# Reordering small jobs around softmax normalisation in a fused cross-attention and feed-forward kernel: key rotation, reciprocal, diagonal, sum's bank, output split

## The chip, the cores and the metric

The kernel runs on one core of a Trainium2 chip. The metric is the device time of one execution in microseconds (us). Three runs of the kernel before gave 943.3 us as the median (941.39 to 945.1).

## The reference

The inputs are `x` (4 batches, 512 tokens, width 256) and a context `ctx` (4 batches, 1024 tokens). All values are fp32. Cut to what matters:

```python
ln = layer_norm(_layernorm(x), gamma_l, beta_l); xn = layer_norm(ctx, gamma_x, beta_x)
q   = (ln @ Wq) * 64 ** -0.5                      # 8 heads of 64
k_x, v_x = split(xn @ Wkv);  k_l, v_l = split(ln @ Wkv)
k   = concat([rope(k_x), k_l]);  v = concat([v_x, v_l])   # 1536 keys
out = softmax(q @ k.T) @ v                        # per batch and head
x   = x + out @ Wo
x   = x + ffn(_layernorm(x))      # gated, weights and activations quantised
```

## The kernel before

The attention part is 16 steps, `n = 4 b + p`: batch `b`, and a pair `p` of heads, one head on each half of the 128 partitions. A step goes over 12 tiles of 128 keys, in three groups `g` of four. For each tile TensorE computes transposed scores T(kt) for 512 queries and both heads (L478): three products of fp32r parts that rebuild fp32 accuracy, and a fourth that subtracts the row maxima by multiplying ones with a diagonal matrix `down`. ScalarE writes exp of it into `prob` (`weigh`, L577). TensorE multiplies `prob` with V (`values`, L490), and GpSimd adds the probabilities up in `acc` (L925). At the end of a step the job SUM (L444) adds over the partitions, which gives the softmax denominators.

The row maxima that a step subtracts are found one step ahead: between the T's of step n TensorE computes plain scores of step n + 1 (MAX, written M0 to M11 here, L457), and VectorE reduces each to a maximum (L753). In a group TensorE's order is T, T, M, T, M, T, M, M (group 1: T4, T5, M4, T6, M5, T7, M6, M7), then the group's jobs from `phase_jobs(n, g)`, then the four `values`. After M11 VectorE forms the negated maxima (L758) and eight small products that write one half of the diagonal (L763); ScalarE writes the other half (`descend`, L625).

The jobs are: K (a third of the next keys; the thirds 0 and 1 are rotated), Q, V (projections, two tiles each), LN (transposes of the next batch's normalised tokens, only in steps with p = 2), WO (output projection of the step before), WT and YT (transposes for the feed-forward part, in the last steps). A rotated K goes a long way: ScalarE copies it (`kraw`, L555), SyncE's queue swaps its halves by DMA, GpSimd multiplies by the sines (L906), VectorE multiplies by the cosines (L727) and adds (`turned`, L745), which gives `kh`; GpSimd then makes the low part `kl` (L909, L911).

PSUM has a ring of three slots of two banks, an `O` bank and one single bank `J0`. `place()` deals the slots out in TensorE's order: each T and M takes a slot, two jobs share one, and whoever takes a slot waits until what was in it three turns earlier has been read (T by its exponential, M by its maximum). One job of each of the groups 1 and 2 (`single`: before the change the first of the list) goes to `J0` instead, and so does SUM. So in group 2 K(n + 2, 0) is in `J0`, and SUM waits until VectorE has read it.

Each engine has its queue in the order in which the program is written:

- VectorE, each group: the maxima; the jobs' own work; in group 0 `norm_out(n - 1)` (reciprocal L770, product L773); `stats` of the next batch at (p, g) = (0, 1), (0, 2), (1, 0); block scales, weight rounding and `token_stats` in the late steps; `turned`; in group 0 last `low_out(n - 1)` (L777).
- ScalarE, each group: four `weigh`; the jobs' copies; in group 0 `high_out(n - 1)` (L588), which waits for `norm_out`; `y_rows` (L605) in steps 14 and 15; `normalise` in steps with p = 1. At the end of a step `take_out` (L582) copies `O`.
- `high_out` and `low_out` split the normalised output into two fp32r parts, `oh` and `ol`, which WO multiplies (L373). LN's low part on VectorE is L711.

The step after the attention, the feed-forward part, runs from about 761 us on and has its own code.

Of the kernel before, what the change touches and what calls it, by code (L numbers as in the profile page):

```python
# [15 lines left out]
ALU = mybir.AluOpType  # L16
# [7 lines left out]
QT = NQ // 128  # L24
# [20 lines left out]
def phase_jobs(n, g):  # L45

    b, p = divmod(n, PAIRS)
    more = b + 1 < B
    out = []
    if g == 0:  # L50
        if n + 1 < STEPS:
            out += [("K", n + 1, 1), ("K", n + 1, 2)]
        if p == 0:
            out += [("V", b, 0, 4), ("V", b, 0, 5)] if n else []
        elif p == 1:
            out += [("V", b, 1, 2)]
        elif p == 2:
            out += [("V", b, 1, 5)] + [("LN", b + 1, 0, 0)] * more
        else:
            out += [("V", b + 1, 0, 0)] * more  # L60
    elif g == 1:
        if n:
            out += [("WO", n - 1, 0), ("WO", n - 1, 1)]
        if p == 0:
            out += [("V", b, 1, 0)]
        elif p == 1:
            out += [("V", b, 1, 3)]
        elif more:
            out += [("LN", b + 1, 0, 1), ("LN", b + 1, 1, 0), ("LN", b + 1, 1, 1)] if p == 2 else \
                [("V", b + 1, 0, 1), ("V", b + 1, 0, 2)]  # L70
    else:
        if n + 2 < STEPS:
            out += [("K", n + 2, 0), ("Q", n + 2)]
        if p == 0:
            out += [("V", b, 1, 1)]
        elif p == 1:
            out += [("V", b, 1, 4)]
        elif more:
            out += [("LN", b + 1, 2, 0), ("LN", b + 1, 2, 1)] if p == 2 else [("V", b + 1, 0, 3)]
    if n == STEPS - 1:  # L80
        out += [("YT", g, kt) for kt in range(DK)]
    weights = {(14, 1): [(0, 0), (0, 1)], (14, 2): [(0, 2), (0, 3), (1, 0), (1, 1)], (15, 0): [(1, 2), (1, 3), (2, 0)],
               (15, 1): [(2, 1)], (15, 2): [(2, 2), (2, 3)]}
    return [("WT", i, j) for i, j in weights.get((n, g), [])] + out if n == STEPS - 1 else \
        out + [("WT", i, j) for i, j in weights.get((n, g), [])]
# [24 lines left out]
def place():  # L110

    content, index, turn, bank, count, used = [], {}, {}, {}, {}, [0] * 7

    def whole(k):
        turn[k] = len(content)
        content.append([k])

    def job(k, at, r=None):  # L120
        index[k], bank[k], turn[k], count[k] = len(index), at, r, used[at]
        used[at] += 1

    def jobs(ks, single):
        half = 0
        for k in ks:
            if k == single:
                job(k, 0)
                continue
            if half == 0:  # L130
                content.append([])
            r = len(content) - 1
            content[r].append(k)
            job(k, 1 + 2 * (r % 3) + half, r)
            half ^= 1

    for k in FIRST:
        if k[0] == "MAX":
            whole(k)
        elif k in BESIDE:  # L140
            r = turn[BESIDE[k]]
            content[r].append(k)
            job(k, 2 + 2 * (r % 3), r)
        elif k[0] != "TURN":
            jobs([k], k if k in SINGLE else None)
    for n in range(STEPS):
        for g in range(GROUPS):
            for i in range(GT):
                whole(("T", n, GT * g + i))
                for u in phase_maxima(n, g).get(i, []):  # L150
                    whole(("MAX", n + 1, u))
            ks = phase_jobs(n, g)
            jobs(ks, ks[0] if g and ks and (n, g) != (STEPS - 1, GROUPS - 1) else None)
        job(("SUM", n), 0)
    jobs([("WO", STEPS - 1, i) for i in range(2)], None)
    return content, index, turn, bank, count
# [53 lines left out]
def build_attention(nc, shared, x, ctx_in, g_x, b_x, g_l, b_l, Wq, Wkv, Wo, Wg, Wu, Wd, cos, sin, eye):  # L210
    wgh, wgl, wdh, wdl, xs, fb, ident, early = shared
    with ExitStack() as st:
# [309 lines left out]
        def _(act):  # L522
# [47 lines left out]
            def weigh(n, kt):  # L570
                t = KT * n + kt
                wait(act, t_ready, t + 1)
                wait(act, pv_done, t - NP + 1)
                wait(act, add_done, t - NP + 1)
                if n and kt == NP - 1:
                    wait_ready(act, ("SUM", n - 1))
                nc.scalar.activation(prob[t % NP], ring[TURN["T", n, kt] % 3][:, :], ACT.Exp).then_inc(exp_done, 1)  # L577
# [6 lines left out]
            def high_out(n):  # L584
                wait(act, norm_done, n + 1)
                if n:
                    wait_ready(act, ("WO", n - 1, 1))
                nc.scalar.activation(oh[:, :], osum[:, :], ACT.Copy).then_inc(oh_done, 1)  # L588
# [68 lines left out]
            for n in range(STEPS):  # L657
                for g in range(GROUPS):
                    for i in range(GT):
                        weigh(n, GT * g + i)  # L660
                    for i, k in enumerate(phase_jobs(n, g)):
                        job(k)
                        if g == 2 and i == 0 and n + 1 < STEPS:
                            descend(n + 1)
                    if g == 0 and n:
                        high_out(n - 1)
                    for b in Y_ROWS.get((n, g), ()):
                        y_rows(b)
                    b, p = divmod(n, PAIRS)
                    if p == 1 and b + 1 < B:  # L670
                        normalise(b + 1, LN_ORDER[g])
                if n < STEPS - 1:
                    take_out(n)
# [4 lines left out]
        def _(dve):  # L678
# [68 lines left out]
            def maximum(n, u):  # L747
                c, qt = keys_of(n, u), u % QT
                M = ring[TURN["MAX", n, u] % 3]
                wait(dve, m_ready, KT * n + u + 1)  # L750
                if u == 0:
                    wait(dve, nm_done, n)
                dve.tensor_reduce(mx[:, :, qt, c], M[:, :].rearrange("p (h k) -> p h k", h=2), AX.X, ALU.max).then_inc(max_done, 1)  # L753
                if u == KT - 1:
                    wait(dve, max_done, KT * (n + 1))
                    for h in range(2):
                        wait(dve, down_done[h], n)
                    dve.tensor_reduce(nm[:, :, :], mx[:, :, :, :], AX.X, ALU.max, negate=True).then_inc(nm_done, 1)  # L758
                    wait(dve, nm_done, n + 1)
                    for half in range(2):  # L760
                        s = slice(64 * half, 64 * half + 64)
                        for qt in range(QT):
                            ins = dve.tensor_scalar(down[n % 2][64:128, qt * 128 + 64 * half:][:, 0:64], ident[s, s],  # L763
                                                    nm[s, 1, qt:qt + 1], None, ALU.mult)
                    ins.then_inc(down_done[1], 1)

            def norm_out(n):
# [42 lines left out]
            def token_stats(i):  # L810
                k = ("WO", QT * i + 3, 1)
                wait_done(dve, k)
                wait(dve, ts_done, i)

                def link(ins):
                    ins.then_inc(ts_step, 1)
                    wait(dve, ts_step, i + 1)
                    dve.memset(carry[:, 0:1], 0.0)

                ts.gather(dve, xs, QT * i, QT * (i + 1), link).then_inc(ts_done, 1)  # L820
# [19 lines left out]
            for n in range(STEPS):  # L840
                b, p = divmod(n, PAIRS)
                for g in range(GROUPS):
                    for i in range(GT):
                        for u in phase_maxima(n, g).get(i, []):
                            maximum(n + 1, u)
                    jobs = phase_jobs(n, g)
                    for k in jobs:
                        job(k)
                    if g == 0 and n:
                        norm_out(n - 1)  # L850
                    if b + 1 < B and (p, g) in STATS_AT:
                        stats(b + 1, STATS_AT[p, g])
                    if (n, g) in W_SCALE:
                        block_scales(W_SCALE[n, g])
                    if (n, g) in W_ROUND:
                        round_weights(W_ROUND[n, g])
                    if (n, g) in TOKEN_STATS:
                        token_stats(TOKEN_STATS[n, g])
                    for k in jobs:
                        if k[0] == "K" and k[2] < 2:  # L860
                            turned(k[1], k[2])
                    if g == 0 and n:
                        low_out(n - 1)
            norm_halves()
            for i in range(2):
                job(("WO", STEPS - 1, i))
# [549 lines left out]
```

## Time and profile before

| | us |
|---|---|
| median of 3 runs | 943.3 (941.39 to 945.1) |
| the profiled execution | 948.82 |
| its span, first to last instruction | 946.9 |
| TensorE busy | 821.4 (87%) |
| VectorE busy | 709.9 (75%) |
| GpSimd busy | 590.9 (62%) |
| ScalarE busy | 484.6 (51%) |
| mean granted TensorE clock | 0.945 of full |

The profile's view of waits sums, for each kind of instruction, the time that its engine stood idle just before it, and names what ended the wait. The timeline lists instructions in order of time with the same idle time in brackets. Names are those of buffers: `ring` is a PSUM ring slot, `J` is `J0`, `mx` the maxima, `prob` and `xs` the exponentials, `toks`, `rot`, `kcos`, `early` and `wgl` are buffers that are used again for other things.

### The profile page before, as it was taken

What the parts mean: (1) busy time and instruction counts of PE and PEld (TensorE: products, weight loads), DVE (VectorE), ACT (ScalarE), POOL (GpSimd) and SP (SyncE); (2) the same over time, 40 slices, a digit from 0 to 9 for tenths busy, and PEclk for the clock granted to TensorE, in tenths of its full rate; (3) what the DMA queues carried; (4) which work ended last, traced back from release to release, by engine and by line L of the source; (5) the groups of instructions that cost most, each with busy time, mean ns of one, the idle gap of its engine ahead of it and who ended that gap; (6) DMA issues with size and microseconds to landing.
All of it is one profiled execution on the core that took longest, in us unless ns stands there. A gap on an engine that the chain in (4) does not pass through costs nothing. (4 is left out here: it accounts for less than half of the span.)

```text
span 946.9 us, 13023 instructions
## 1 busy us (share of the span) xinstructions
PE 821.4 (87%) x4779; PEld 531.6 (56%) x4779; DVE 709.9 (75%) x879; ACT 484.6 (51%) x688; POOL 590.9 (62%) x349
## 2 busy tenths in 40 slices
PE   6799898999999889999998899999897969972088
PEld 4555555666656555665554566556453548751088
DVE  6867767867787698587678777888897275699975
ACT  5254465644446465445565545444354534798650
POOL 3578886777869577777886577779697600161300
PEclk9999999999999999999999899999997979995589
DMA  8110000002000000100000002000010000000002
GB/s 269 49 42 12 13 11 12 12 12 67 4 21 12 12 12 12 56 12 12 13 15 9 12 12 89 1 23 5 20 34 1 1 1 1 0 1 0 0 23 68
DMA packets 19406, 23.20 MB, mean 24 GB/s; under 512 B 3600, under 2 KB 13968, under 8 KB 19344
## 3 DMA queue, kind: packets, MB, share of 16 engines
q1 hardware_dynamic: 18112, 22.29, 8.0%
q8 instruction: 40, 0.66, 0.3%
q10 hardware_dynamic: 1232, 0.07, 0.1%
q14 instruction: 22, 0.18, 0.1%
HBM read 11.87 MB, written 2.10 MB: 15 GB/s over the span
## 5 line engine op out<-in xcount | busy, mean ns | idle before, releaser
L753 DVE TENSOR_REDUCE mx<-ring 128x2 f32<-128x1024 f32 x192 | 229.5, 1222 | 109.0 <-PE ring L457 108.1
L925 POOL TENSOR_TENSOR acc<-acc,prob 128x1024 f32<-128x1024 f32 x96 | 230.1, 2397 | 22.1 <-ACT prob L577 9.6
L577 ACT ACTIVATE prob<-ring 128x1024 f32<-128x1024 f32 x128 | 127.7, 1025 | 130.6 <-PE ring L478 130.3
L925 POOL TENSOR_TENSOR acc<-acc,xs 128x1024 f32<-128x1024 f32 x47 | 112.4, 2391 | 9.0 <-ACT xs L577 4.2
L478 PE MATMUL ring<-qh,kh 64*128 64x512 f32 x384 | 91.9, 473 | 12.8 <-DVE mx L753 8.7
L909 POOL TENSOR_TENSOR kcos<-kcos,rot 128x512 f32<-128x512 f32 x32 | 43.3, 1354 | 86.1 <-DVE kh L745 86.1
L457 PE MATMUL ring<-kh,qh 64*128 64x512 f32 x384 | 79.6, 433 | 18.1 <-DVE kh L745 16.7
L478 PEld LDWEIGHTS ring<-qh,kh 64*128 64x128 f32 x384 | 37.0, 188 | 83.0 <-issue 39.7
L478 PE MATMUL ring<-ql,kh 64*128 64x512 f32 x384 | 77.7, 398 | 0.0
L478 PE MATMUL ring<-qh,kl 64*128 64x512 f32 x384 | 77.6, 398 | 0.0
L577 ACT ACTIVATE xs<-ring 128x1024 f32<-128x1024 f32 x64 | 63.6, 1021 | 26.3 <-PE ring L478 26.3
L906 POOL TENSOR_TENSOR rot<-rot,cs 128x512 f32<-128x512 f32 x32 | 41.9, 1309 | 39.4 <-DMA rot<-early 39.4
L457 PEld LDWEIGHTS ring<-kh,qh 64*128 64x128 f32 x384 | 37.2, 188 | 49.7 <-issue 23.6
L490 PE MATMUL O<-prob,early 128*64 128x512 f32 x256 | 59.8, 598 | 0.0
L490 PE MATMUL O<-prob,vals 128*64 128x512 f32 x256 | 59.8, 598 | 0.0
L1208 POOL TENSOR_TENSOR f_G<-f_G,xs 128x2048 f32<-128x2048 f32 x3 | 13.8, 4590 | 68.6 <-DVE xs L1304 68.6
L770 DVE RECIPROCAL rinv<-J 128x512 f32<-128x512 f32 x15 | 50.2, 3347 | 0.0
L373 PE MATMUL ring<-vwh,wgl 128*128 128x256 f32 x172 | 48.7, 283 | 0.0
L373 PE MATMUL ring<-vwl,wgh 128*128 128x256 f32 x172 | 48.6, 282 | 0.0
L373 PE MATMUL ring<-vwh,wgh 128*128 128x256 f32 x172 | 48.5, 282 | 0.0
L922 POOL TENSOR_TENSOR acc<-prob 128x1024 f32<-128x1024 f32 x16 | 38.2, 2390 | 14.5 <-ACT prob L577 10.2
L911 POOL TENSOR_TENSOR kl<-kcos,kh 128x512 fp32r<-128x512 f32 x32 | 43.8, 1369 | 2.5
(253 smaller groups left out, 1990.4 us busy)
## 6 DMA issues: line engine op xcount, KB each, us to landing
rot<-early SPq DMA_DIRECT2D x128, 64.0 KB, 2.0
toks<-in_ctx SPq DMA_DIRECT2D x8, 512.0 KB, 5.0
out<-xs SPq DMA_DIRECT2D x8, 256.0 KB, 2.1
xs<-in_x SPq DMA_DIRECT2D x1, 1536.0 KB, 14.6
vals<-in_L_xattn_Wkv SPq DMA_DIRECT2D x2, 512.0 KB, 9.7
toks<-in_L_ffn_w_gate SPq DMA_DIRECT2D x1, 768.0 KB, 5.1
toks<-in_L_ffn_w_up SPq DMA_DIRECT2D x1, 768.0 KB, 8.2
cs<-in_L_ffn_w_down SPq DMA_DIRECT2D x1, 768.0 KB, 4.2
```

The lines of the kernel that those rows point to most:

```text
L373: mm = pe.matmul(out, a(k), c(k), start=i == 0, stop=i == len(steps) - 1)
L457: mm = pe.matmul(M[:, h * 512:(h + 1) * 512], qh[n % 2][s, qt * 128:(qt + 1) * 128], kh[n % 2][s, c * 512:(c + 1) * 512], start=True, stop ...
L478: mm = pe.matmul(S[:, h * 512:(h + 1) * 512], a[s, cols], c[s, :], start=i == 0, stop=i == 3)
L490: mm = pe.matmul(O[64 * h:64 * h + 64, :], vals[p // 2][:, kt, p % 2 * 128 + 64 * h:][:, 0:64], prob[t % NP][:, h * 512:(h + 1) * 512], st ...
L577: nc.scalar.activation(prob[t % NP], ring[TURN["T", n, kt] % 3][:, :], ACT.Exp).then_inc(exp_done, 1)
L753: dve.tensor_reduce(mx[:, :, qt, c], M[:, :].rearrange("p (h k) -> p h k", h=2), AX.X, ALU.max).then_inc(max_done, 1)
L770: dve.reciprocal(rinv[:, :], J[BANK[k]]).then_inc(job_done[BANK[k]], 1)
L906: pool.tensor_tensor(rot[i], rot[i], sin_s[:, i * NQ:(i + 1) * NQ], ALU.mult).then_inc(sin_done[i], 1)
L909: pool.tensor_tensor(kcos[i], kcos[i], rot[i], ALU.add).then_inc(k_full[i], 1)
L911: pool.tensor_tensor(lo, kcos[i], hi.bitcast(F32), ALU.subtract).then_inc(k_lo[i], 1)
L922: pool.tensor_tensor(acc[:, :], prob[(t - 1) % NP], prob[t % NP], ALU.add).then_inc(add_done, 2)
L925: pool.tensor_tensor(acc[:, :], acc[:, :], prob[t % NP], ALU.add).then_inc(add_done, KT - end if kt == end else 1)
```

## The change

In LN's list for p = 2 the job LN(b + 1, 0, 1) moves from group 1 to group 0. In group 1 the two WO jobs go from the head of the list to its end, so V, or LN in steps with p = 2, is first and takes `J0`. In group 2 `J0` goes to V where V is last (steps with p = 0, 1, 3, except the last batch's p = 3), and K goes into the ring with Q. `high_out` moves on ScalarE from the end of group 0 to between the second and third exponential of group 1; `low_out` moves on VectorE from the end of group 0 to behind the third tile's maximum of group 1, M5. On VectorE `token_stats` goes behind `turned`, the `stats` of group 0 (p = 1) too, and in steps with p = 2 `norm_out` as well; in other steps `norm_out` stays ahead of `turned`. The eight products L763 become two, each over 64 partitions x 256 elements with both inputs read repeatedly.

```diff
         elif p == 2:
-            out += [("V", b, 1, 5)] + [("LN", b + 1, 0, 0)] * more
+            out += [("V", b, 1, 5)] + [("LN", b + 1, 0, 0), ("LN", b + 1, 0, 1)] * more
...
     elif g == 1:
-        if n:
-            out += [("WO", n - 1, 0), ("WO", n - 1, 1)]
...
-            out += [("LN", b + 1, 0, 1), ("LN", b + 1, 1, 0), ("LN", b + 1, 1, 1)] if p == 2 else \
+            out += [("LN", b + 1, 1, 0), ("LN", b + 1, 1, 1)] if p == 2 else \
                 [("V", b + 1, 0, 1), ("V", b + 1, 0, 2)]
+        if n:
+            out += [("WO", n - 1, 0), ("WO", n - 1, 1)]
...
-            jobs(ks, ks[0] if g and ks and (n, g) != (STEPS - 1, GROUPS - 1) else None)
+            jobs(ks, None if not g or not ks or (n, g) == (STEPS - 1, GROUPS - 1) else ks[-1] if g == 2 and ks[-1][0] == "V" else ks[0])
...
                         weigh(n, GT * g + i)
+                        if g == 1 and i == 1 and n:
+                            high_out(n - 1)
...
-                    if g == 0 and n:
-                        high_out(n - 1)
...
-                        for qt in range(QT):
-                            ins = dve.tensor_scalar(down[n % 2][64:128, qt * 128 + 64 * half:][:, 0:64], ident[s, s],
-                                                    nm[s, 1, qt:qt + 1], None, ALU.mult)
+                        ins = dve.tensor_tensor(down[n % 2][64:128, :].rearrange("p (q k) -> p q k", q=QT)[:, :, s],
+                                                ident[s, s].unsqueeze(1).to_broadcast([64, QT, 64]),
+                                                nm[s, 1, :].unsqueeze(2).to_broadcast([64, QT, 64]), ALU.mult)
...
                             maximum(n + 1, u)
+                        if g == 1 and i == 2 and n:
+                            low_out(n - 1)
                     jobs = phase_jobs(n, g)
                     for k in jobs:
                         job(k)
-                    if g == 0 and n:
+                    if g == 0 and n and p != 2:
                         norm_out(n - 1)
-                    if b + 1 < B and (p, g) in STATS_AT:
+                    if b + 1 < B and (p, g) in STATS_AT and g:
                         stats(b + 1, STATS_AT[p, g])
...
-                    if (n, g) in TOKEN_STATS:
-                        token_stats(TOKEN_STATS[n, g])
                     for k in jobs:
                         if k[0] == "K" and k[2] < 2:
                             turned(k[1], k[2])
-                    if g == 0 and n:
-                        low_out(n - 1)
+                    if (n, g) in TOKEN_STATS:
+                        token_stats(TOKEN_STATS[n, g])
+                    if g == 0 and n and p == 2:
+                        norm_out(n - 1)
+                    if b + 1 < B and (p, g) in STATS_AT and not g:
+                        stats(b + 1, STATS_AT[p, g])
```

## Rows read from the trace of the kernel before

**Rows 1.** Waits, whole span: engine, line <- releaser: us in total, times, longest.

```profile
PE ring L457 <- DVE kh L745: 16.7, 12, 2.2
PE ring L478 <- DVE mx L753: 8.7, 12, 2.8
PE J L444 <- DVE wgl L740: 7.1, 1, 7.1
PE J L444 <- DVE kcos L727: 6.7, 5, 2.1
PE ring L373 <- ACT prob L577: 6.5, 15, 0.7
ACT oh L588 <- DVE osum L773: 55.4, 15, 5.6
```

**Rows 2.** Stretches of one step each (p = 0, 2): us, PE PEld DVE ACT POOL busy, clock.

```profile
399.00:442.00 43.00, 42.58 (x264) 26.53 (x262) 31.82 (x47) 20.04 (x31) 33.54 (x21) 1.00 0.09 25
...
485.00:536.00 51.00, 44.06 (x252) 26.59 (x254) 39.33 (x40) 26.37 (x40) 32.33 (x16) 0.93 0.05 11
```

**Rows 3.** Timeline of step 6 (p = 2), VectorE: start, us, engine, line, instruction.

```profile
324.28 3.35 DVE L770 RECIPROCAL rinv<-J 128x512 f32<-128x512 f32 x1
328.27 0.68 DVE L745 TENSOR_TENSOR kh<-kcos,rot 128x512 fp32r<-128x512 f32 x1
329.05 1.81 DVE L777 TENSOR_TENSOR ol<-osum,oh 128x512 fp32r<-128x512 f32 x1
...
342.64 2.86 DVE L711 TENSOR_TENSOR wgl<-lnf,wgh 128x512 fp32r<-128x512 f32 x1
```

**Rows 4.** The same step on GpSimd and TensorE; in brackets the idle time before.

```profile
322.54 1.27 POOL L906 TENSOR_TENSOR rot<-rot,cs 128x512 f32<-128x512 f32 x1 [1.40 <-DMA rot<-early]
329.03 1.28 POOL L909 TENSOR_TENSOR kcos<-kcos,rot 128x512 f32<-128x512 f32 x1 [5.22 <-DVE kh L745]
331.96 4.90 POOL L925 TENSOR_TENSOR acc<-acc,xs 128x1024 f32<-128x1024 f32 x2
...
329.10 0.50 PE L457 MATMUL ring<-kh,qh 64*128 64x512 f32 x2 [2.19 <-DVE kh L745]
332.05 0.50 PE L478 MATMUL ring<-qh,kh 64*128 64x512 f32 x2 [0.64 <-DVE mx L753]
346.69 0.50 PE L478 MATMUL ring<-qh,kh 64*128 64x512 f32 x2 [2.77 <-DVE mx L753]
```

**Rows 5.** Timeline of step 5 (p = 1): TensorE's M4, VectorE's low part behind `turned`.

```profile
283.05 0.68 DVE L777 TENSOR_TENSOR ol<-osum,oh 128x512 fp32r<-128x512 f32 x1
...
283.28 0.50 PE L457 MATMUL ring<-kh,qh 64*128 64x512 f32 x2 [1.09 <-DVE kh L745]
```

**Rows 6.** Timeline of step 8 (p = 0): T6's exponential on ScalarE, M6 and M7.

```profile
419.33 1.03 ACT L577 ACTIVATE prob<-ring 128x1024 f32<-128x1024 f32 x1 [0.36 <-PE ring L478]
...
420.48 0.87 PE L457 MATMUL ring<-kh,qh 64*128 64x512 f32 x4
```

**Rows 7.** Timeline of step 14, group 2: the diagonal, and what SUM waits for.

```profile
708.18 9.44 DVE L763 TENSOR_SCALAR wdh<-ident,nm 64x64 fp32r<-64x64 f32 x8
717.66 0.56 DVE L740 TENSOR_TENSOR wgl<-J,wgh 128x384 fp32r<-128x384 f32 x1
```

**Rows 8.** Groups of VectorE from 60 to 760 us: busy us, mean ns.

```profile
L777 DVE TENSOR_TENSOR ol<-osum,oh 128x512 fp32r<-128x512 f32 x15 | 19.3, 1288 | 1.5 <-ACT oh L588 0.7
...
L791 DVE TENSOR_TENSOR ol<-osum,oh 128x256 fp32r<-128x256 f32 x1 | 0.4, 426 | 0.2 <-ACT oh L594 0.2
```

**Rows 9.** Timeline of step 15: ScalarE's queue, and T7 on TensorE.

```profile
734.77 2.06 ACT L605 ACTIVATE rot<-xs,fb 128x256 f32<-128x256 f32 x4
...
737.79 0.78 PE L478 MATMUL ring<-qh,kh 64*128 64x512 f32 x2 [2.35 <-ACT xs L577]
```

**Rows 10.** Stretches at the half clock (first and last but one of six): columns as in Rows 2.

```profile
109.80:113.20 3.40, 3.40 (x20) 2.55 (x16) 1.59 (x2) 1.54 (x3) 3.08 (x7) 0.50 0.00 0
714.00:724.20 10.20, 5.93 (x20) 2.59 (x22) 7.39 (x11) 2.18 (x6) 5.71 (x3) 0.50 0.01 2
```

## The prediction

> **What bounds the kernel now.** I read the waits first, to see who makes TensorE stand still; then busy time by step, to see which steps are full; then the timeline of single steps, to see what is late next when a wait goes. In a step with p = 0 TensorE is busy for 42.6 of 43.0 us [rows 2], so nothing that other engines save there can shorten it. The change can win only where TensorE waits. In the attention part these waits are [rows 1]: 16.7 us for `kh` before a MAX (12 times), 8.7 for a maximum to free a ring slot, 7.1 and 6.7 before SUM for `J0`, 6.5 for an exponential before the first ring job of group 0 (15 times, 0.43 each), and in step 15 2.35 for an exponential [rows 9]. Together that is 48 us of 947. ScalarE's 55.4 us in front of `high_out` [rows 1] look larger, but TensorE seldom waits for ScalarE, so they are no gain in themselves. Steps with p = 2 are the bad ones: 51 us for 44.1 us of busy TensorE [rows 2].
>
> **SUM's bank.** Five times SUM waits 6.7 us in all, until VectorE has read K out of `J0` [rows 1]; K's read stands behind the diagonal. V in `J0` is read by ScalarE, long before SUM, so these 6.7 us go. But K is the first job of group 2 and now takes a ring slot, and its slot is free only when T11's exponential is done. That is the position of group 0's first job, which waits 0.43 us each step [rows 1]. V is last in group 2 in 11 steps (n = 0, 1, 3, 4, 5, 7, 8, 9, 11, 12, 13): 11 x 0.43 = 4.7. Net **-2.0**.
>
> **`turned` ahead of the statistics (p = 1, and token statistics).** In step 5 M4 waits 1.09 us for `kh` [rows 5]. With `turned` ahead of `stats` that wait is gone, but VectorE has the same work before max 4, and T7 can't start before max 4 has freed its slot. What leaves VectorE's queue ahead of max 4 is only the low part, 0.68 us [rows 5], and a little of M4's own latency. So of each stall about 0.9 comes back: steps 1, 5, 9 give **-2.7**; step 12, with token statistics, **-0.7**. In step 14 M0 waits for the K that token statistics held in step 13; the shorter diagonal there makes VectorE earlier too: **-1.3**.
>
> **Reciprocal behind `turned` (p = 2).** Step 6 in the old order: sines ready at 323.8 [rows 4], reciprocal at 324.28, product, `turned` at 328.27, low part until 330.9 [rows 3], M4 at 329.10 after 2.19 us, T7 at 332.05 after 0.64 [rows 4]. In the new order VectorE has one more LN low part (some 0.7), then `turned` to 325.8, so M4 at about 327.4 doesn't wait. The reciprocal follows to 329.15. GpSimd, which sat idle for 5.22 us until `kh` came [rows 4], starts at 325.9: two operations of 1.3 to 1.6, then an addition of 2.45 (two take 4.90) [rows 4] from 328.8. The product has both inputs in SBUF, and such products are the ones that stretch beside these additions: the low part averages 1.29 and took 0.68 in one step and 1.81 in another [rows 3, 5, 8], LN's low part took 2.86 [rows 3]. So I let the product wait for the addition's end, 331.2: max 4 from 331.9, T7 at 333.2, **1.1 later** than now. Without that wait it is 331.0, 1.0 earlier. I take the wait, since the addition starts 0.35 before the product. What is won comes later: T11 at 346.69 waits 2.77 [rows 4] behind three LN low parts of up to 2.86. There are two now, and GpSimd, ahead by 3 us, is through with its additions when they come; followed on, T11 is at 344.6 to 346.3, 0.4 to 2.1 earlier. Steps 6 and 10: -1.2 each; step 2, without the later stall, +1.1. Together **-1.3**.
>
> **Step 14.** It too has p = 2, without LN. GpSimd has the feed-forward weights' scaling in its queue there and gets to the sines late, so the reciprocal lies fully between `turned` and max 4, and WO comes directly behind M7 and needs the low part: +1.8, between 0 and +3.9. Then the diagonal: eight products took 9.44 us beside additions, and SUM waited 7.10 for the `J0` read behind them [rows 1, 7]. The nearest row to a new product, 64 partitions x 256, is 0.43 us for 128 x 256 [rows 8]; alone the pair is 0.8, and each waiting out an addition 2 x (0.43 + 2.45) = 5.8. The first waits 1.8, as the first of the eight did, the second a whole addition: 5.0 us, SUM's wait falls to about 2.1, **-5.0** (-7.1 to -3.6). Net **-3.2**. In the other steps the diagonal is followed by reads that nobody waits for once SUM is off that bank.
>
> The Trainium skill ("SBUF — State Buffer", Who interferes with whom) has it that a product of two SBUF inputs and a GpSimd operation that reads SBUF lock each other out for a whole instruction, whichever is first. The 2.86 and 9.44 agree; by that rule the two products wait at most twice, which is the 5.8 already there, and the rule speaks against putting the reciprocal's product where GpSimd is just released.
>
> **Output's split.** The low part leaves the place ahead of max 4, where it delayed T7 in steps 3, 7 and 11 by 0.36 each, part of the 8.7 [rows 1]: **-1.1**. It comes back behind max 5, ahead of max 6, 7 and the reads of WO. WO needs it: in steps with p = 0 and 1 it is due some 1.9 us after max 5 (M7 at 0.4 to 0.5 [rows 6] and V's twelve products, an estimate), and takes 0.7 alone or 3.1 behind a whole addition; I take a mean wait of 0.25 in seven steps, **+1.8** (0 to 1.2 each). In p = 3 two V's and in p = 2 two LN's are in front, which cover it. `high_out`, 0.6 us, now stands between the exponentials of T5 and T6. T6's exponential ended at 420.36, and M6, which takes its slot, began at 420.48 [rows 6]: the slack is 0.1, the exponential will be about 0.3 later, so M6 loses 0.2 in 14 steps, **+2.8**. In step 15 T7 waited 2.35, since `high_out` and four `y_rows` (2.06) stood in front of the exponentials [rows 9]. That goes, but WO then waits for a low part beside additions: **-1.5** (-2.35 to 0).
>
> **The clock.** Six stretches of the attention, 30.6 us in all, ran at 1.2 instead of 2.4 GHz [rows 10] (two of the six are shown); each came within 5 us after a TensorE stall of 2.07 us or more. A full stretch of 3.4 us costs 1.7. Steps 1, 13, 14 and 15 lose most of their stalls; if all four stretches went, it would be some 8.5. But stalls of 2.19 and 2.77 in step 6 [rows 4] were followed by none, and p = 2 keeps its stalls. I take **-5** (0 to -10).
>
> **The sum.** -2.0 - 2.7 - 0.7 - 1.3 - 1.3 - 3.2 - 1.1 + 1.8 + 2.8 - 1.5 = -9.2; with the clock -14.2. The profiled execution took 948.8 (span 946.9 and 1.9 around it), so its like would be 934.6. The median of the runs is 943.3, 5.5 below it; taken from that, **929**. From about 761 us on nothing changes.
>
> **The rivals.**
>
> - *B, the stalls close altogether: 917.* The product in p = 2 meets no addition (T7 1.0 earlier instead of 1.1 later, three steps: -6.3) and the clock gives back 10 instead of 5: 929 - 11 = 918, less 1 for step 14. For it: every stretch at half clock stands behind a stall. Against: GpSimd's queue is full whenever `kh` comes earlier. The Trainium skill ("TensorE: Matmul & The Clock Gate", What's actually happening) says that the array's clock is halved by default and that activity releases it; by that fewer stalls mean a faster clock, up to the 15 that the six stretches could cost at all. The trace agrees behind six stalls and not behind the two of step 6.
> - *C, new waits eat the gain: 942.* The clock gives nothing (+5), WO waits 1.0 instead of 0.25 in seven steps (+5), M6 0.45 instead of 0.2 (+3.5): 929 + 13 = 942. For it: the full steps have no slack, and each of these waits is new to them. Against: they are short, and TensorE has other jobs ahead of WO.
> - *D, slower: 957.* The one mechanism is the reciprocal between `turned` and max 4 in p = 2. Each such step holds max 4 for 3.35 + 0.7, and if the low part and the LN parts each also wait for an addition, T7 and WO lose 1.1 + 2.45 in four steps: +14.2 where I have -1.3 and +1.8. With SUM in step 14 saving only 2.5 (+2.5), the clock falling there four more times (+6.8 instead of -5): 929 + 28 = 957. It decides from where T7 of step 6 would start later than about 334.5.
> - *E, SUM's bank isn't free after all: 935.* V is ScalarE's last job of group 2, behind the raw K, the diagonal's half and Q; if it came after `values`, the 6.7 would stay. Against: in group 2 ScalarE waits for VectorE only once, for the negated maxima, and four `values` follow V on TensorE before SUM.
>
> **How the numbers follow.** My forecast 0.50, B 0.17, C 0.20, D 0.08, E 0.05. The forecast's own range is 922 to 937; to leave out no more than 2 in 10 it reaches to B and C: **916 to 942**. About 0.5% can be told from no change, 4.7 us: faster below 938.6, the forecast, B and E, less the forecast's upper tail, 0.70; within it C and that tail, 0.20; slower D and the rest, 0.10.
>
> **What would show it.** Right: no wait of SUM for K's read; a wait of 0.4 at L373 for an exponential twice a step; M4's waits for `kh` near zero while L478's waits for `mx` in p = 2 grow; SUM of step 14 waiting 2, not 7. Wrong: p = 2 steps as short as the others (B), waits of L373 for `ol` of 1 us in each step (C), p = 2 steps above 52 us (D).

## The result, and the profile after

Four runs of the changed kernel gave 928.3 us as the median (926.25 to 929.04), beside 942.35 for the kernel before (938.0 to 945.1): a ratio of 0.985 (0.981 to 0.989), some 14 us less. A later set of runs gave 0.986 (0.981 to 0.991). The profiled execution of the changed kernel took 926.25, with a span of 924.3.

The view of waits of the changed kernel, with the lines that answer to [rows 1] (engine, line <- releaser: us in total, times, longest):

```profile
PE ring L478 <- DVE mx L753: 16.6, 10, 3.4
PE ring L373 <- ACT prob L577: 6.1, 15, 0.7
PE ring L373 <- ACT xs L577: 4.4, 11, 0.4
PE J L373 <- DVE ol L777: 2.1, 1, 2.1
ACT oh L588 <- DVE osum L773: 9.4, 4, 2.8
```

The waits for `kh` (16.7) have shrunk to 0.9, both of them in step 0. SUM's waits for K's read (6.7) are gone, and its 7.1 in step 14 is 0.58 (below). In their place stand 8 us more at L478 for a maximum, and 4.4 us of eleven waits of a job for an exponential: the K in the ring. ScalarE's 55.4 us in front of the output's split are 9.4.

Step 6 again (p = 2), VectorE, GpSimd and TensorE in turn, against [rows 3, 4]:

```profile
320.06 1.52 DVE L711 TENSOR_TENSOR wgl<-fb,wgh 128x512 fp32r<-128x512 f32 x1 [2.08 <-ACT fb L546]
321.50 0.68 DVE L711 TENSOR_TENSOR wgl<-lnf,wgh 128x512 fp32r<-128x512 f32 x1
322.11 0.68 DVE L745 TENSOR_TENSOR kh<-kcos,rot 128x512 fp32r<-128x512 f32 x1
322.71 3.34 DVE L770 RECIPROCAL rinv<-J 128x512 f32<-128x512 f32 x1
326.08 2.29 DVE L773 TENSOR_TENSOR osum<-osum,rinv 128x512 f32<-128x512 f32 x1
328.30 2.34 DVE L753 TENSOR_REDUCE mx<-ring 128x2 f32<-128x1024 f32 x2
...
325.48 5.12 POOL L929 TENSOR_TENSOR acc<-acc,xs 128x1024 f32<-128x1024 f32 x2
...
324.40 0.40 PE L457 MATMUL ring<-kh,qh 64*128 64x512 f32 x2
329.57 0.80 PE L478 MATMUL ring<-qh,kh 64*128 64x512 f32 x2 [3.37 <-DVE mx L753]
```

M4, at 324.40, has no wait any more. GpSimd, released by `kh`, is in an addition from 325.48 on, 0.6 us before the product wants to start, and the product takes 2.29 instead of 0.69. Max 4 begins at 328.30, and T7 waits 3.37. Steps 2 and 10 show the same wait (3.41 in both).

Step 14: T3, T7 and WO on TensorE, then the diagonal and SUM, against [rows 7]; L762 is the pair of products:

```profile
662.95 0.50 PE L478 MATMUL ring<-qh,kh 64*128 64x512 f32 x2 [2.20 <-DVE mx L753]
679.59 0.50 PE L478 MATMUL ring<-qh,kh 64*128 64x512 f32 x2 [1.58 <-DVE mx L753]
683.35 0.35 PE L373 MATMUL J<-woh,oh 128*128 128x256 f32 x1 [2.10 <-DVE ol L777]
...
698.56 2.92 DVE L762 TENSOR_TENSOR wdh<-ident,nm 64x256 fp32r<-64x256 f32 x2
701.52 0.56 DVE L740 TENSOR_TENSOR wgl<-J,wgh 128x384 fp32r<-128x384 f32 x1
...
702.13 1.08 PE L444 MATMUL J<-acc,ones 128*64 128x512 f32 x4 [0.58 <-DVE wgl L740]
```

The stretches of steps 8 and 10, against [rows 2], and the sum of the five stretches at the half clock that the attention still has (the last line; 30.6 us before [rows 10]):

```profile
394.70:437.90 43.20, 42.40 (x262) 26.18 (x260) 30.69 (x43) 19.66 (x30) 33.97 (x21) 1.00 0.10 29
480.10:525.70 45.60, 41.81 (x252) 25.27 (x250) 33.63 (x31) 25.94 (x39) 31.94 (x16) 0.96 0.05 13
...
sum 16.50, PE 15.90 PEld 11.22 DVE 13.24 ACT 7.48 POOL 15.78; mean PE 3.18 PEld 2.24 DVE 2.65 ACT 1.50 POOL 3.16
```

The stretch of 51 us in [rows 2] is a little wider than step 10. From the end of one SUM to the end of the next, step 10 went from 49.8 to 45.6 us, and a second profile of the kernel before (told below) has it at 46.1. The full step with p = 0 became 0.2 to 0.4 longer.

### The profile page after: what moved, and what is told of

The parts are those of the page before. It is cut to its first block and busy times, and to the rows that moved or that the text cites. A ratio compares the mean times of both kernels' runs of the same rounds, so it can differ in the third digit from the quotient of the medians.

```text
span 924.3 us, 12924 instructions
## 1 busy us (share of the span) xinstructions
PE 817.0 (88%) x4779; PEld 529.6 (57%) x4779; DVE 676.7 (73%) x783; ACT 482.1 (52%) x688; POOL 590.5 (64%) x349
## 5 line engine op out<-in xcount | busy, mean ns | idle before, releaser
L929 POOL TENSOR_TENSOR acc<-acc,xs 128x1024 f32<-128x1024 f32 x47 | 115.1, 2449 | 5.8 <-POOL acc L929 2.5
L478 PE MATMUL ring<-qh,kh 64*128 64x512 f32 x384 | 91.1, 470 | 16.9 <-DVE mx L753 16.6
L478 PEld LDWEIGHTS ring<-qh,kh 64*128 64x128 f32 x384 | 36.1, 184 | 87.3 <-issue 38.1
L478 PE MATMUL ring<-qh,kl 64*128 64x512 f32 x384 | 76.6, 394 | 0.0
L478 PE MATMUL ring<-ql,kh 64*128 64x512 f32 x384 | 76.3, 393 | 0.0
L913 POOL TENSOR_TENSOR kcos<-kcos,rot 128x512 f32<-128x512 f32 x32 | 41.1, 1285 | 52.7 <-DVE kh L745 52.7
L373 PE MATMUL ring<-wgh,wdh 128*128 128x512 f32 x90 | 39.4, 438 | 14.1 <-ACT prob L577 6.1
L555 ACT ACTIVATE early<-ring 128x512 f32<-128x512 f32 x29 | 17.3, 598 | 51.2 <-PE ring L373 51.2
L915 POOL TENSOR_TENSOR kl<-kcos,kh 128x512 fp32r<-128x512 f32 x32 | 41.3, 1291 | 2.5
L1104 PE MATMUL f_bank<-f_yh,wgh 128*128 128x512 f32 x96 | 38.4, 400 | 4.2 <-ACT early L1141 2.0
```

The costliest lines, as they stand in the source:

```text
L373: mm = pe.matmul(out, a(k), c(k), start=i == 0, stop=i == len(steps) - 1)
L478: mm = pe.matmul(S[:, h * 512:(h + 1) * 512], a[s, cols], c[s, :], start=i == 0, stop=i == 3)
L913: pool.tensor_tensor(kcos[i], kcos[i], rot[i], ALU.add).then_inc(k_full[i], 1)
L915: pool.tensor_tensor(lo, kcos[i], hi.bitcast(F32), ALU.subtract).then_inc(k_lo[i], 1)
L929: pool.tensor_tensor(acc[:, :], acc[:, :], prob[t % NP], ALU.add).then_inc(add_done, KT - end if kt == end else 1)
L1104: mm = pe.matmul(o[:, :], a[:, (kt * 2 + g) * FF + ot * 128:][:, 0:128], c[:, kt * TOK + n * 512:][:, 0:512], start=i == 0, stop=i == len( ...
```

## The experiments

Each run is told by its ratio to the kernel before, measured beside it; the changed kernel stands at 0.985. Where two runs were not measured in the same set, their difference in us is taken from the two ratios. The edits are against the changed kernel, unless the text says otherwise.

| run | median, us | ratio to before (95%) |
|---|---|---|
| changed kernel, first / again | 928.3 / 928.95 | 0.985 (0.981 to 0.989) / 0.986 (0.981 to 0.991) |
| eight products back | 932.5 | 0.992 (0.990 to 0.995) |
| K back in the single bank | 922.6 | 0.981 (0.978 to 0.984) |
| reciprocal ahead of `turned` again | 926.0 | 0.986 (0.982 to 0.989) |
| reciprocal ahead of the LN parts | 919.0 | 0.977 (0.974 to 0.980) |
| both halves of the split back | 940.3 | 0.998 (0.995 to 1.001) |
| the high half alone back | 939.45 | 0.997 (0.994 to 0.9995) |
| statistics first again | 935.1 | 0.995 (0.992 to 0.998) |
| kernel before with the pair alone | 934.25 | 0.992 (0.989 to 0.996) |
| two corrections together | 912.9 | 0.972 (0.966 to 0.977) |

### The pair of products

```diff
-                        ins = dve.tensor_tensor(down[n % 2][64:128, :].rearrange(...)[:, :, s], ...)
+                        for qt in range(QT):
+                            ins = dve.tensor_scalar(down[n % 2][64:128, qt * 128 + 64 * half:][:, 0:64], ...)
```

> The changed kernel with the diagonal's eight small products back in place of the two. Theory (only what stands in front of SUM counts): the pair pays in step 14 alone, where SUM waits for a read behind the diagonal; its wait grows from 0.6 to 5 to 7 us, other steps keep their length, 5 to 8 us longer in all, about 934 to 936. Rival (VectorE's time counts everywhere): the pair takes 33 us of VectorE's busy time away, and without it every step is longer by 0.5 to 1 us, some 12 us or more in all, above 938.

The run measured 932.5 us, against the kernel before 0.992 instead of 0.985, so the pair is worth some 6 us here, as the theory had it, though not all where it put it. SUM of step 14 waits 2.8, not 5 to 7, and that step is 3.2 us longer. The rest lies elsewhere: five waits for `kh` where the changed kernel has two, three of WO for the low part where it has two, and 2.1 us more at L478 for a maximum.

```profile
PE ring L457 <- DVE kh L745: 2.9, 5, 0.9
PE J L444 <- DVE wgl L740: 2.8, 1, 2.8
PE ring L373 <- DVE ol L777: 2.5, 3, 1.0
```

(The waits of that run.) Neither theory holds whole: the pair's time counts in a few steps beside step 14, not in all. No SUM of this run waits for K's read: with the eight products back, V in the single bank is enough to remove that wait.

### SUM's bank

```diff
-            jobs(ks, None if not g or ... else ks[-1] if g == 2 and ks[-1][0] == "V" else ks[0])
+            jobs(ks, ks[0] if g and ks and (n, g) != (STEPS - 1, GROUPS - 1) else None)
```

> The changed kernel with K back in the single bank in group 2 and V back in the ring. Theory of the prediction: eleven waits of 0.4 us for T11's exponential go (-4.4) and SUM's waits for K's read come back whole (+6.7): 2 us longer, about 930. Rival: since the two products end sooner than the eight, K is read before SUM needs it, SUM's waits stay below 2 us in all, and the kernel is 2 to 4 us shorter, about 925.

The run measured 922.6 us, a ratio of 0.981. The rival holds: the kernel is some 4 us shorter, not 2 longer. The intervals of the two ratios still overlap, so the waits have to confirm it. Here is the timeline of step 5 in that run, where SUM had waited 1.02 us before the change:

```profile
299.09 3.78 DVE L762 TENSOR_TENSOR down<-ident,nm 64x256 fp32r<-64x256 f32 x2
302.90 0.69 DVE L727 TENSOR_TENSOR kcos<-J,cs 128x512 f32<-128x512 f32 x1
...
304.70 1.03 PE L444 MATMUL J<-acc,ones 128*64 128x512 f32 x4
```

K is read out of the bank at 303.6, and SUM starts at 304.70 with no wait before it. No SUM of this run waits for K, the eleven waits for T11's exponential are gone, and the steps that had them are 0.4 to 0.5 us shorter. The next run asks the same the other way round, with the pair as the only edit to the kernel before:

> The kernel before with one edit, the two broadcast products in place of the eight small ones. Theory after the run with K back in the single bank (the pair, not the bank, frees SUM): K's read out of the bank comes before SUM needs it, so the waits of 6.7 us go with no new wait for the exponential, and SUM of step 14 waits 0.5 to 2 instead of 7.1: 11 to 13 us less and 2 to 4 from the clock, about 926 to 930, as much as the whole change. Theory of the prediction (the bank frees SUM, the pair counts in step 14 alone): 5 us less, about 935 to 938.

The run measured 934.25 us, 0.992, 7 us less. By the time it lies between the two theories, but the waits decide for the first:

```profile
PE ring L457 <- DVE kh L745: 16.3, 11, 3.3
PE J L444 <- POOL acc L925: 5.7, 1, 5.7
```

The line of SUM waiting for K's read (6.7 before) is gone without any change to the banks. Step 14 has a new wait in the old one's place: the read behind the diagonal is done, but GpSimd's sum is not, and SUM waits 5.7 for it instead of 7.1. M0 of that step also waits longer for `kh`, 3.3 instead of 1.5. Together that is about what 926 to 930 missed.

### The reciprocal in the steps with p = 2

```diff
-                    if g == 0 and n and p != 2:
+                    if g == 0 and n:
                         norm_out(n - 1)
...
-                    if g == 0 and n and p == 2:
-                        norm_out(n - 1)
```

> The changed kernel with reciprocal and product ahead of the rotated K's last step in the steps with p = 2, as before the change. Theory (what counts is when VectorE is through with all that stands ahead of max 4, and the product waits 1.6 us for GpSimd only because K's part released GpSimd first): the product takes 0.7 instead of 2.3 us, M4 waits 2 to 2.5 us, T7 waits 0.3 to 0.7, so T7 is 0.4 to 0.8 us earlier in steps 2, 6 and 10; the kernel is the same within 2 us or up to 3 shorter. Rival (K's part ahead of the reciprocal is what shortened these steps): M4 waits as long as before the change, T7 after it, 2 to 3 us per step longer, 936 or more.

The run measured 926.0 us, 0.986, the same as the changed kernel. VectorE and TensorE of step 6 in that run:

```profile
324.93 0.69 DVE L773 TENSOR_TENSOR osum<-osum,rinv 128x512 f32<-128x512 f32 x1
325.54 0.69 DVE L745 TENSOR_TENSOR kh<-kcos,rot 128x512 fp32r<-128x512 f32 x1
326.91 2.39 DVE L753 TENSOR_REDUCE mx<-ring 128x2 f32<-128x1024 f32 x2 [0.69 <-PE ring L457]
...
326.37 0.50 PE L457 MATMUL ring<-kh,qh 64*128 64x512 f32 x2 [2.39 <-DVE kh L745]
328.19 0.50 PE L478 MATMUL ring<-qh,kh 64*128 64x512 f32 x2 [0.15 <-DVE mx L753]
```

The product takes 0.69 beside an idle GpSimd, M4 waits 2.39 and T7 0.15: 2.54 together, against 3.37 in the changed kernel. In step 14, though, SUM now waits 5.4 for GpSimd's sum, and the time stays the same. So in steps 2, 6 and 10 putting K's part ahead of the reciprocal had moved the wait from M4 to T7 and added the product's wait for GpSimd to it. The next run puts the reciprocal where VectorE stood idle, 2.08 us in step 6, for LN's second half:

```diff
                     for k in jobs:
+                        if g == 0 and n and p == 2 and k[0] == "V":
+                            norm_out(n - 1)
                         job(k)
...
-                    if g == 0 and n and p == 2:
-                        norm_out(n - 1)
```

> The changed kernel with reciprocal and product, in the steps with p = 2, ahead of the LN low parts, where VectorE stood idle 2 us for LN's second half. Theory (a queue with a hole and a lock): the reciprocal fills the hole, the product meets an idle GpSimd (0.7 us), K's last step comes at 324 in step 6 instead of 322.1, still ahead of M4; T7's wait of 3.4 us falls below 0.6 in steps 2, 6 and 10, 8 to 9 us less in all and 2 to 4 more from the clock: 915 to 919. Rival (VectorE's work ahead of max 4 is simply too much): T7 still waits 2 us or more in these steps, 924 to 928.

The run measured 919.0 us, 0.977, at the edge of what the theory asked. The waits bear it out:

```profile
313.79 3.35 DVE L770 RECIPROCAL rinv<-J 128x512 f32<-128x512 f32 x1
317.18 0.69 DVE L773 TENSOR_TENSOR osum<-osum,rinv 128x512 f32<-128x512 f32 x1
317.79 0.68 DVE L711 TENSOR_TENSOR wgl<-fb,wgh 128x512 fp32r<-128x512 f32 x1
318.39 0.69 DVE L711 TENSOR_TENSOR wgl<-lnf,wgh 128x512 fp32r<-128x512 f32 x1
318.99 0.69 DVE L745 TENSOR_TENSOR kh<-kcos,rot 128x512 fp32r<-128x512 f32 x1
320.74 1.23 DVE L753 TENSOR_REDUCE mx<-ring 128x2 f32<-128x1024 f32 x1 [1.06 <-PE ring L457]
```

(VectorE in step 6 of that run.) All four products of two SBUF inputs take 0.7 us, and VectorE now waits 1.06 for TensorE ahead of max 4. The same amount of work, in another order, takes the whole stall out of steps 2, 6 and 10, and no stretch at the half clock is left there.

### The output's split

```diff
-                        if g == 1 and i == 1 and n:
-                            high_out(n - 1)
...
+                    if g == 0 and n:
+                        high_out(n - 1)
```

(and the same for `low_out` on VectorE)

> The changed kernel with both halves of the output's split back at the end of group 0, as before the change. Theory (the low part ahead of max 4 delays T7, the high part ahead of T4's exponential delays T7 of step 15): T7 waits longer by the low part in steps 1, 5, 9, 12 (0.7 us each) and in p = 2 (0.7 to 1.8), 0.4 in p = 3, and 2.35 in step 15; WO's waits for the low part go (2.8 us in steps 4 and 14): 4 to 7 us longer, 932 to 935. Rival of the prediction (the move itself costs 0.2 us per step at M6 and WO waits, and wins 1.1 and 1.5): 2 us shorter, about 926.

The run measured 940.3 us, 0.998. Nearly the whole gain of the change is lost, 12 us, twice what the theory asked, and the prediction's rival is out. ScalarE and TensorE of step 6 in that run:

```profile
330.55 0.63 ACT L588 ACTIVATE oh<-osum 128x512 fp32r<-128x512 f32 x1 [5.46 <-DVE osum L773]
331.09 1.92 ACT L577 ACTIVATE xs<-ring 128x1024 f32<-128x1024 f32 x2
...
332.15 0.80 PE L478 MATMUL ring<-qh,kh 64*128 64x512 f32 x2 [3.62 <-ACT xs L577]
```

The high half waits 5.46 us for the product, T4's exponential stands behind it, and TensorE waits 3.62 for the exponential. The next run tells which half does it. It moves the high half alone, the first part of the edit above.

> The changed kernel with the output's high part alone back at the end of group 0 on ScalarE; the low part stays behind M5's maximum. Theory (ScalarE's queue: behind the high part stand the normalisation and the exponentials of T4 and T5, and they wait for the product): the wait of T7 for an exponential is back, about 1.6 us in p = 1, 3.6 in p = 2 and 2.4 to 2.9 in step 15, as with both parts moved back, and the kernel is 8 to 12 us longer, 936 to 940. Rival (the low part ahead of max 4 made the difference): less than half of it, below 934.

The run measured 939.45 us, 0.997, 11 us longer than the changed kernel. The high half alone brings back 22.3 us of waits for an exponential, as much as both halves:

```profile
PE ring L478 <- ACT xs L577: 22.3, 8, 3.6
PE ring L478 <- DVE mx L753: 3.3, 3, 2.2
```

The theory holds, with 1.64 us in steps 1, 5 and 9, 3.6 in steps 2, 6 and 10, 3.5 in step 14 and 3.05 in step 15. Not all of the 22.3 is new: in steps 2, 6 and 10 the changed kernel's T7 stands 3.4 us for a maximum instead, and its 16.6 us of such waits fall to 3.3 here. The net at L478 is 9 us. Read the other way, this run shows that all the other edits together bring 0.35% (0.05 to 0.65) without the high half's move. That move alone, on the kernel before, was not run.

### The statistics

```diff
+                    if (n, g) in TOKEN_STATS:
+                        token_stats(TOKEN_STATS[n, g])
                     for k in jobs:
                         if k[0] == "K" and k[2] < 2:
                             turned(k[1], k[2])
-                    if (n, g) in TOKEN_STATS:
-                        token_stats(TOKEN_STATS[n, g])
```

(and `stats` of group 0 likewise)

> The changed kernel with stats (p = 1) and token statistics ahead of the rotated K's last step again, as before the change. Theory (VectorE has the same work ahead of max 4, so the order moves the wait from T7 to M4 and loses only M4's own latency): M4 waits about 1.0 us in steps 1, 5 and 9 and 1.5 in step 12, T7 then 0.3 to 0.5 more; M0 of step 14 waits about 2; 2 to 4 us longer than the changed kernel on the same chip. Rival (the order is what shortened these steps): the waits of the kernel before come back whole, 6 us or more longer.

The run measured 935.1 us beside 928.95 for the changed kernel in the same set of runs, 6 us longer, which is the rival's time. From one SUM to the next, steps 1, 5 and 9 are 0.7 longer each and step 12 is 1.3 longer, 3.4 in all, as the theory had it. Step 14 is 3.5 longer and step 2 is 1.1 longer. The waits, and step 14 in this run and in the changed kernel beside it (columns as in [rows 2]):

```profile
PE ring L478 <- DVE mx L753: 14.0, 10, 3.4
PE ring L457 <- DVE kh L745: 9.0, 7, 2.8
...
663.70:713.20 49.50, 40.74 (x232) 24.89 (x232) 37.73 (x46) 21.25 (x35) 39.06 (x22) 0.90 0.08 22
658.90:705.50 46.60, 37.81 (x234) 21.41 (x232) 40.40 (x47) 23.26 (x39) 38.86 (x22) 0.99 0.08 23
```

The waits for `kh` are 9.0 us in place of 1.1, and 2.6 us at L478 go. M4 waits 1.08 in steps 1, 5 and 9 and 1.54 in step 12, where in the changed kernel T7 waits 0.49 and 0.94; T7 doesn't wait there, though 0.3 to 0.5 was expected. So the theory of the waits holds for these four steps, and the order itself costs the 3.4 us that it asked. In step 14 M0 waits 2.83 for `kh`, but TensorE's larger waits of that step add up to 8.8 us in both kernels. What differs there is the clock, 0.90 against 0.99. Up to SUM of step 15 this execution had 27 us at the half clock and the other 17, which is up to 5 us; whether the order causes this or chance does, one profile of each doesn't show.

### The two kernels again, and both corrections together

> The kernel before, unchanged, profiled once more. Its first profile took 948.8, 6 us above the median of its runs. Theory (the clock after a stall is a matter of chance from one execution to the next): the same waits as in the first profile within 0.3 us each, fewer or other stretches at the half clock, and a time of 938 to 943. Rival (the profile itself adds time or waits): again 946 or more with the same stretches.

This execution took 938.8 us, 10 below the first profile of the same kernel. The waits for `kh`, K's read and T3's exponential are there as before, but not the one for a maximum:

```profile
PE ring L457 <- DVE kh L745: 16.5, 12, 2.2
PE J L444 <- DVE wgl L740: 7.1, 1, 7.1
PE J L444 <- DVE kcos L727: 5.7, 4, 2.1
PE ring L478 <- DVE mx L753: 1.8, 8, 0.4
```

There 8.7 us [rows 1] have become 1.8: the wait of 2.77 of T11 in steps 6 and 10 [rows 4] isn't in this execution, nor is the one of 0.6 at T7. The theory expected the same waits and named only the clock, the rival only the profile. But it was also how LN's low parts met GpSimd's additions: the three parts ahead of T11 in step 6 took 2.62, 2.88 and 2.86 us in the first profile and 2.05, 2.86 and 0.68 here. With the pair as its only edit the kernel had that wait in step 6 (2.81) and not in step 10.

> The changed kernel, unchanged, beside the run with the statistics first and against the kernel before on another chip. Theory: the same waits of T7 (3.4 us in steps 2, 6 and 10) and of L373 as in its first profile, within 0.2 us each, since they come from the order of the queues; a ratio of 0.983 to 0.989. Rival (the waits depend on how the queues happen to meet): one or more of the three T7 waits is below 2 us, and the time moves by 2 us or more.

The median is 928.95 us, and T7's waits of step 2, 6 and 10 are 3.41, 3.38 and 3.42: these come from the order. The one wait that differs much is SUM's in step 14, 2.2 instead of 0.58; the pair ahead of it took 4.5 us, 2.9 in the first profile.

The two corrections that paid, K in the single bank and the reciprocal ahead of the LN parts, together:

> The changed kernel with two corrections together: in the steps with p = 2 reciprocal and product ahead of the LN low parts, and K in the single bank in group 2. Theory (both effects are apart, one in group 0 of p = 2, one in group 2 of the others): the gains add, 9 us and 5 us less than the changed kernel, about 914. Rival (with K in the single bank in p = 0, 1, 3 the reads in front of SUM get late again once the steps are shorter): 917 to 920.

The run measured 912.9 us, 0.972 (0.966 to 0.977), and the gains add. This kernel is 28 us faster than the one before and, by the ratios, 13 faster than the changed one. The largest waits left in the attention part, in a profiled execution that took 918.0 us, are:

```profile
PE ring L373 <- ACT prob L577: 6.4, 15, 0.6
PE ring L478 <- DVE mx L753: 5.5, 7, 2.5
PE ring L373 <- DVE ol L777: 4.0, 6, 1.0
PE J L444 <- POOL acc L929: 4.0, 1, 4.0
```

## Why the prediction was right, and where its steps were not

The forecast was 929 and the measurement 928.3, in the range of 916 to 942. The way of reckoning was right: TensorE's waits were the thing to count. From the second profile of the kernel before (938.8) to the changed kernel's (926.25), TensorE's waits for `kh`, maxima, exponentials, the low part and SUM's bank fall from 41.6 to 32.8 us in all, and the time at the half clock from 27 to 17 us, which is up to 5 us. The sum had -9.2 and -5. But several terms behind the -9.2 were wrong and offset each other, so that the match to a microsecond is luck.

- **What holds.** With `turned` ahead of the statistics, T7 keeps 0.49 us in steps 1, 5 and 9, as the chain through max 4 said; in steps 5 and 9 that wins 0.9 each, as forecast. In p = 2 the product does wait for the addition: from M4 to T7 it is 5.2 us (324.40 to 329.57), 5.8 forecast (327.4 to 333.2). The Trainium skill ("SBUF — State Buffer", Who interferes with whom) has it that a VectorE instruction with two SBUF inputs and a GpSimd instruction that reads SBUF exclude each other for a whole instruction; the product's 2.29 us beside a running addition, and 0.69 without one, agree. By that rule the prediction let the pair of products wait for at most two additions, an estimate of 5.8 us; the longest pair took 4.9. The ring costs K 0.40 us in eleven steps, 4.4 (4.7 forecast). In step 8, where it was read, M6 lost at most 0.1, less than the 0.2 forecast. WO waits for the low part in one of the seven steps with p = 0 and 1, 0.76 (1.8 forecast). The 1.1 of steps 3, 7 and 11 came, and step 15 won 1.0 to 1.3 (1.5 forecast).
- **SUM's bank: a gain counted that another part brings anyway.** The step gave SUM's 6.7 us to V in the single bank, for a net of -2.0, and gave the pair no share of it. The runs show that either edit takes the 6.7 away without the other. Beside the pair the bank's edit therefore wins nothing and costs the changed kernel the eleven ring waits, 4.4 us. The pair was sized at -5.0, in step 14 alone; it is worth 6 to 7.
- **The split: the largest miss.** The terms were -1.1 + 1.8 + 2.8 - 1.5 = +2.0, because ScalarE's 55.4 us hardly held TensorE up. That was true only of the kernel before, where TensorE came to M4 just as late. With M4's wait gone, ScalarE's queue is next in line: without the high half's move 22 us of waits for an exponential appear, 9 us net. The move is worth 10 to 12 us of the changed kernel, since the gains that the sum gave to the other reorderings hold only with it. The step that failed is the one that read a wait as harmless without asking what is late next. It spoiled the share of each part more than the total, since the sum took all parts together.
- **p = 2 and LN.** The -2.4 of steps 6 and 10 rested on a wait of T11 that one execution showed and the second profile didn't. Against that second profile steps 2, 6 and 10 are 0.8, 0.7 and -0.5 us longer, so this part won nothing. The order of reciprocal and K's part by itself is worth nothing.
- **Step 14.** T7 waits 1.58 and WO 2.10 for the low part, 3.7 in all where M4 and T7 waited 1.03 and 0.16: +2.5, near the +1.8 forecast. SUM there waits 0.6 to 2.2 instead of 7.1, -5 to -6.5. The forecast of -5.0 holds a slip: a pair of 5.0 us in place of 9.44 saves 4.4. The -1.3 for M0 did not come: token statistics, 4.1 us of VectorE, now stand ahead of max 0, and T3 waits 2.20 for it where M0 waited 1.53 for `kh`. It is the mechanism that the prediction itself gave for p = 1, the same work ahead of the maximum, not applied here.
- **The clock.** The changed kernel has 17 us at the half clock in place of 30.6: at most 7 us, 5 were forecast. In the second profile of the kernel before it was 27 us. All five stretches of the changed kernel's attention part began within 1.2 us of the end of a TensorE stall of 2.1 us or more. In the kernel before two of the six began inside such a stall, not after it, and three stalls of 2.2 to 2.8 us had no stretch.
- **Profiled execution and median.** The sum was made against 948.8 and taken from the median. From first profile to first profile the kernel won 22.6 us, not 14. The second profile of the kernel before shows that the 6 us above the median were chance waits and clock, part of which the sum counted as gains. Taking the difference from the median was right, but its size was partly luck.
- **What stays open.** Taken out one at a time, the pair, the high half's move and the order of the statistics are worth some 7, 11 and 6 us, and the bank costs 4. Their sum of some 20 is more than the 14 of the change, so the parts seem to depend on one another. No run took back LN's move to group 0 or WO's place at the end of group 1's list, so their share isn't known.

## What to carry to other kernels

Before calling a wait on an engine off the path harmless, ask who would wait for it once the wait in front is gone: without this one move the other edits together brought 0.35%. A step's order on an engine matters by the holes it fills and by whom it releases, not by its urgency alone; the reciprocal paid nothing ahead of or behind K's part, and 7 to 9 us in a hole before both. Test each part of a bundle alone: one of these parts cost 4 us, since another part had already brought its gain.

## What the runs showed of the hardware

A VectorE product with both inputs in SBUF takes 0.69 us (128 x 512) beside an idle GpSimd, and 2.29, 2.30 and 2.31 in steps 2, 6 and 10 of the changed kernel, in which a GpSimd addition of 2.4 us had started 0.6 us earlier. The four other runs that keep this order of VectorE's queue in group 0 show the same 2.29 to 2.31 in these steps. The reciprocal, which reads PSUM, took 3.34 to 3.35 us in all runs. So the price of such a meeting is fixed by the order of two queues and can be planned around, as the run with the reciprocal ahead of the LN parts did. Which of the two engines meets the other can, on the other hand, differ from one execution to the next, and with it 2.8 us of T11 in two steps of the kernel before.
